# Expert layer, two-token attention, expert layer and their norms: separate programs, or one program over four chunks

## What was changed

The four stages become one block. Six PSUM banks, one bank for all turns (`turn_ps`) and one small one are shared by the stages. The code is unrolled over the chunks. A chunk is now tiles 2c, 2c+1 of both batch rows, so that the pair stage can work on it. `Norm` does a chunk at a time: statistics on DVE, the inverse root on POOL with a power function in place of the reciprocal and ScalarE's square root (6 steps; 15 for the pair stage, whose second norm's variance is worked out from the first's), scales on DVE, turns on PE, copies on ScalarE. `run_flow` inserts the norm of a finished chunk for the next stage into each engine's queue at fixed points of the running stage, and routes half of the tiles at a time. The pair stage's y0 is read from xT, so its copies go; POOL makes y1 - y0 of a chunk at once. All weights of the three stages and of the recurrence are loaded at the block's start. The sums and products are otherwise the same.

```diff
...
+class Shared:
+    def __init__(self, core, ctx):
+        self.banks = core.psum(ctx, "banks", [P, 6, CW])
+        self.turn_ps = core.psum(ctx, "turn_ps", [P, CW])
+        self.small_ps = core.psum(ctx, "small_ps", [P, CW])
...
+        self.normed = core.sbuf(ctx, "normed", [P, 2, CHUNK, P])
...
+    def wait_empty(self, pe, item):
+        if self.latest:
+            pe.wait_ge(self.turn_copied.sem, self.copied_at[self.latest])
+        self.latest = item
...
+class Norm:
...
+        def inverse_root_of(var, eps, out):
+            then(pool.tensor_scalar(shifted, var, 1.0, eps, ALU.mult, ALU.add))
+            then(pool.tensor_tensor(out, shifted, self.core.minus_half[:, 0:CHUNK], ALU.pow))
+            then(pool.tensor_tensor(spare, out, out, ALU.mult))
+            then(pool.tensor_tensor(spare, spare, shifted, ALU.mult))
+            then(pool.tensor_scalar(spare, spare, -0.5, 1.5, ALU.mult, ALU.add))
+            return pool.tensor_tensor(out, out, spare, ALU.mult)
...
+    def turn(self, pe, c):
+        pe.wait_ge(self.normed_ready.sem, self.normed_ready.at(c + 1))
+        self.shared.wait_empty(pe, ("norm", self.k, c))
+        for j in range(CHUNK):
+            last = pe.transpose(self.shared.turn_ps[:, j * P:(j + 1) * P], self.shared.normed[:, c % 2, j, :],
+                                self.core.ident)
+        last.then_inc(self.shared.turn_filled.sem, 1)
...
+class Experts:
...
+    def step_pe(self, pe, c, before, insert):
+        for m in range(HIDDEN_BLOCKS):
+            n = c * HIDDEN_BLOCKS + m
+            if n + self.UP_AHEAD < CHUNKS * HIDDEN_BLOCKS:
+                self.up(pe, n + self.UP_AHEAD, before)
+            self.down(pe, n, before)
+            if m == 8:
+                insert("turn")
+            if m == 10:
+                insert("route")
+            if m == HIDDEN_BLOCKS - 2:
+                insert("ahead")
...
+    def step_dve(self, dve, c, insert):
+        insert("stats")
+        for e in range(EXPERTS):
+            self.add(dve, c, e)
+            if e == 4:
+                insert("scale")
+            if e == 5:
+                insert("route")
...
+class PairAttention:
+    LATE = True
...
+    def head_pe(self, pe, before):
...
+        last.then_inc(self.vo_ready.sem, 1)
+        self.query(pe, 0, before)
...
+    def step_pe(self, pe, c, before, insert):
+        for r in range(PAIRED):
+            t = c * PAIRED + r
+            dy = self.dy[:, c % 2, r * P:(r + 1) * P]
+            if t:
+                self.query(pe, t, before)
+                if r == 0:
+                    insert("turn")
+                self.half(pe, t - 1, 0)
...
+            self.product(pe, 2, dy, "k", self.k_ready)
+            if t:
+                self.half(pe, t - 1, 1)
...
+            self.product(pe, 4, dy, "v", self.v_ready)
+            if t:
+                self.out(pe, t - 1)
+            if r == 0:
+                insert("route")
+        insert("ahead")
+
+    def tail_pe(self, pe, insert):
+        for half in range(2):
+            self.half(pe, SEQ_TILES - 1, half)
+        insert("turn")
+        self.out(pe, SEQ_TILES - 1)
...
+    def step_act(self, act, c, insert):
...
+            act.copy(self.q[:, :].rearrange("p (b n) -> p b n", b=2), self.shared.banks[:, 0:2, :]).then_inc(self.q_copied.sem, 1)
+            if t and r == 0:
+                insert("turn")
+            if t:
+                self.halves(act, t - 1)
...
+    def step_dve(self, dve, c, insert):
...
+            last.then_inc(self.ctx_ready.sem, 1)
+            if t:
+                self.add(dve, t - 1)
+            if r == 0:
+                insert("stats")
+        insert("scale")
+        insert("route")
...
+def run_flow(core, shared, stages, norms, loads, arrived):
...
+    def stage_turns(k, c):
+        if k == 0 and c == 0:
+            return [(norms[0], 2, None), (norms[0], 3, None)]
+        if c == 0:
+            return [(norms[k], CHUNKS - 1, stages[k - 1])]
+        return [(norms[k + 1], c - 1, stages[k])]
+
+    def turns(k, c):
+        if stages[k].LATE:
+            return stage_turns(k, c - 1) if c else []
+        return stage_turns(k, c)
...
+        @block.sync
+        def _(sp):
+            for dst, src, sem in loads:
+                sp.dma_start(dst, src).then_inc(sem, 16)
+            sp.wait_ge(*arrived)
...
+            norms[0].turn(pe, 0)
+            norms[0].turn(pe, 1)
+            stages[0].head_pe(pe, None)
+            stages[0].route_pe(pe, 0)
+            for k, stage in enumerate(stages):
+                before = stages[k - 1] if k else None
+                for c in range(CHUNKS):
+                    stage.step_pe(pe, c, before, lambda point: insert(k, c, point))
+                stage.tail_pe(pe, lambda point: insert(k, CHUNKS, point))
+            norms[-1].turn(pe, CHUNKS - 1)
...
+            last.wait_final(dve, CHUNKS - 1)
+            norms[-1].stats(dve, CHUNKS - 1)
+            norms[-1].scale(dve, CHUNKS - 1)
...
+                loads = [(moe[:, :], w_moe, ready["moe"].sem), (pair[:, :], w_pair, ready["pair"].sem),
+                         (rec[:, :], w_rec, ready["rec"].sem)]
...
-        experts()
-        pair()
-        experts()
-        recurrence()
+        experts_pair_experts_recurrence()
...
```

More of the change, by code:

```diff
@@ L83, with __init__ @@
 class Count:
-    def __init__(self, handle):
+    def __init__(self, handle, before=0):
         self.sem = handle
-        self.before = 0
+        self.before = before
     def at(self, n):
@@ L119, in semaphore, with counted @@
         return self.counts[name]
+    def counted(self, name, total):
+        count = self.semaphore(name)
+        now = Count(count.sem, count.before)
+        count.passed(total)
+        return now
 def field(tile, places, name):
@@ L152, in _ @@
             dve.memset(core.twos[:, :], 2.0)
+            dve.memset(core.minus_half[:, :], -0.5)
     loaded.passed(16 * len(loads))
@@ new lines, in top_two_of_half, with then @@
+def top_two_of_half(dve, step, done, scores, rank, picks, best, work):
+    tiles = ROUTE_TILES
+    wide = [P, tiles, EXPERTS]
+    left, equal, order = work
+    n = [done]
+    def then(ins):
+        ins.then_inc(step.sem, 1)
+        n[0] += 1
+        dve.wait_ge(step.sem, step.at(n[0]))
+    here = scores
+    for i in range(2):
+        top = best[:, i, :]
+        then(dve.tensor_reduce(top, here, AX.X, ALU.max))
+        then(dve.tensor_tensor(equal, here, top[:, :, None].to_broadcast(wide), ALU.is_equal))
+        then(dve.tensor_tensor(equal, equal, rank[:, None, :].to_broadcast(wide), ALU.mult))
+        then(dve.tensor_reduce(order, equal, AX.X, ALU.max))
+        then(dve.tensor_tensor(picks[:, i, :, :], equal, order[:, :, None].to_broadcast(wide), ALU.is_equal))
+        if i == 0:
+            then(dve.scalar_tensor_tensor(left, picks[:, 0, :, :], -4.0, scores, ALU.mult, ALU.add))
+            here = left
+    return n[0]
@@ L2296, in recurrence @@
-        def recurrence():
-            with ExitStack() as inner:
-                xT = core.sbuf(inner, "xT", [P, TOKENS])
-                rec = core.sbuf(inner, "rec", [P, W_REC_W])
-                stage_norm(core, x, 1e-5, xT=xT, loads=[(rec[:, :], w_rec)], stats=core.stats)
+                shared = Shared(core, inner)
+                moe = core.sbuf(inner, "w_moe", [P, W_MOE_W])
+                pair = core.sbuf(inner, "w_pair", [P, W_PAIR_W])
+                ready = {name: core.counted(f"{name}_weights_loaded", 16) for name in ("moe", "pair", "rec")}
@@ new lines, in experts_pair_experts @@
+                loaded = {name: (count.sem, count.at(16)) for name, count in ready.items()}
+                xT = [core.sbuf(inner, f"xT_{i}", [P, TOKENS]) for i in range(2)]
+                affine = (field(pair, W_PAIR, "ln_scale"), field(pair, W_PAIR, "ln_bias"))
+                norms = [Norm(core, inner, shared, 0, xT[0], 1e-5, taken=core.stats),
+                         Norm(core, inner, shared, 1, xT[1], 1e-5, 1e-6, affine, loaded["pair"]),
+                         Norm(core, inner, shared, 2, xT[0], 1e-5),
+                         Norm(core, inner, shared, 3, xT_rec, 1e-5, by_batch=True)]
@@ new lines, in experts_pair_experts @@
+                buffers = [core.sbuf(inner, name, [P, Experts.BUF, CW]) for name in ("relu", "square")]
+                stages = [Experts(core, inner, shared, norms[0], moe, loaded["moe"], buffers),
+                          PairAttention(core, inner, shared, norms[1], pair, loaded["pair"]),
+                          Experts(core, inner, shared, norms[2], moe, loaded["moe"], buffers)]
+                loads = [(moe[:, :], w_moe, ready["moe"].sem), (pair[:, :], w_pair, ready["pair"].sem),
+                         (rec[:, :], w_rec, ready["rec"].sem)]
@@ L2301, in recurrence, with experts_pair_experts_recurrence @@
+                run_flow(core, shared, stages, norms, loads, loaded["rec"])
+        def experts_pair_experts_recurrence():
```

(4 more changed lines are left out.)

807 lines of the change are left out of this document (470 added, 337 removed).

## The computation

```python
x = x + _L0_attn_a_ref(_layernorm(x, axis=-1), ...)   # attention over 1024 tokens, rotary
x = x + _L0_ffn_ref(_layernorm(x, axis=-1), L0_ffn_router_w, L0_ffn_w1, L0_ffn_w2)
x = x + _L0_attn_b_ref(_layernorm(x, axis=-1), L0_attn_b_ln_scale, L0_attn_b_ln_bias, L0_attn_b_qkv_kernel, L0_attn_b_out_kernel)
x = x + _L0_ffn_ref(_layernorm(x, axis=-1), L0_ffn_router_w, L0_ffn_w1, L0_ffn_w2)
x = x + _L1_attn_a_ref(_layernorm(x, axis=-1), ...)   # recurrence
...
# _L0_ffn_ref: eight experts, four of width 128 and four of 256
probs = jax.nn.sigmoid(xf @ router_w.T)
topw, sel = jax.lax.top_k(probs, 2)
topw = topw / (topw.sum(-1, keepdims=True) + 1e-20)
h = jnp.square(jax.nn.relu(jnp.einsum('td,edw->tew', xf, W1e)))
out = jnp.einsum('ted,te->td', jnp.einsum('tew,ewd->ted', h, W2e), combine)   # combine: topw at sel, else 0
# _L0_attn_b_ref: a second norm (eps 1e-6, scale, bias), 16 heads of 64,
# causal attention over the first axis, which has length 2 here (the "sequence" is the batch)
logits = jnp.einsum('qbhd,kbhd->bhqk', q, k) * scale
ctx = jnp.einsum('bhqk,kbhd->qbhd', jax.nn.softmax(jnp.where(causal, logits, -1e10), axis=-1), v)
return jnp.einsum('sbk,kh->sbh', ctx, out_kernel)
```

## Where the time went without the edit

| | us |
|---|---|
| three runs | 1148.51, 1149.41, 1148.20 |
| median | 1148.51 |
| the profiled execution | 1149.3 |
| its span, from the first to the last instruction | 1147.6 |
| PE busy | 954.1 (83%) |
| DVE busy | 703.4 (61%) |
| ACT busy | 601.8 (52%) |
| POOL busy | 130.9 (11%) |
| mean granted PE clock | 0.883 of full speed |

### One profiled run, no edit

The page is one execution under the profiler, slowest core; times in us unless marked ns, Lnnn a source line. Parts: engine busy times, 40 slices in busy tenths (PEclk is TensorE's granted clock), DMA queues, the critical chain, the costliest instruction groups (busy, mean ns, idle before and its releaser), DMA issues. The chain is left out here.

```text
span 1147.6 us, 18882 instructions
## 1 busy us (share of the span) xinstructions
PE 954.1 (83%) x6684; PEld 489.2 (43%) x6684; DVE 703.4 (61%) x1538; ACT 601.8 (52%) x1143; POOL 130.9 (11%) x244
## 2 busy tenths in 40 slices
PE   4326999999969993898899778985699999996898
PEld 2212333332237772465677534543233333323554
DVE  4968999995053446475544574334889999503432
ACT  1222488778825762322477543335167877883333
POOL 0130122212100000000000010002022222211000
PEclk9655799999988996898799897998579999988899
DMA  3031111100010002000100000004411110000000
GB/s 96 28 115 52 30 57 30 30 3 2 1 56 1 0 1 92 1 0 3 53 0 0 10 19 15 0 0 115 116 30 48 40 29 3 3 1 33 1 9 27
DMA packets 22563, 33.03 MB, mean 29 GB/s; under 512 B 5824, under 2 KB 14400, under 8 KB 22080
## 3 DMA queue, kind: packets, MB, share of 16 engines
q1 hardware_dynamic: 22488, 32.04, 9.7%
HBM read 24.29 MB, written 7.34 MB: 28 GB/s over the span
## 5 line engine op out<-in xcount | busy, mean ns | idle before, releaser
L1162 ACT ACTIVATE probs<-score_ps 128x512 f32<-128x512 f32 (+2 forms) x640 | 310.4, 571 | 75.2 <-PE score_ps L1050 73.0
L1113 DVE TENSOR_REDUCE negmax<-side_ps 128x2 f32<-128x1024 f32 (+3 forms) x256 | 285.5, 1169 | 24.5 <-PE side_ps L1015 23.4
L1050 PE MATMUL score_ps<-q_stack,k_stack 54*128 54x512 bf16 (+3 forms) x768 | 168.6, 347 | 7.2 <-ACT probs L1162 3.4
L1073 PE MATMUL sums_ps<-probs,v_tok 128*9 128x512 f32 (+3 forms) x1536 | 163.7, 506 | 2.3 <-ACT sums L1152 2.2
L1015 PE MATMUL side_ps<-k_stack,q_stack 54*128 54x512 bf16 (+3 forms) x768 | 142.0, 370 | 9.8 <-DVE negmax L1113 8.7
L1527 DVE SCALAR_TENSOR_TENSOR x<-out_ps,share,x 128x128 f32 x256 | 72.1, 344 | 85.9 <-PE out_ps L1452 83.3
L1452 PEld LDWEIGHTS out_ps<-moe,square 128*128 128x128 f32 x768 | 100.2, 191 | 44.0 <-issue 42.5
L1200 POOL TENSOR_SCALAR_AFFINE_SELECT probs<-probs 128x512 f32<-128x512 f32 (+1 forms) x120 | 78.8, 672 | 287.1 <-ACT probs L1162 280.5
L1441 PE MATMUL hidden_ps<-xT,moe 128*128 (+1 forms) x192 | 101.4, 615 | 0.2
L1452 PE MATMUL out_ps<-moe,square 128*128 128x128 f32 x768 | 100.6, 275 | 0.0
L1050 PEld LDWEIGHTS score_ps<-q_stack,k_stack 54*128 54x128 bf16 x768 | 55.1, 96 | 97.2 <-ACT probs L1162 76.4
(11 more groups left out here) (202 smaller groups left out, 1230.7 us busy)
## 6 DMA issues: line engine op xcount, KB each, us to landing
moe<-w_moe SPq DMA_DIRECT2D x2, 1540.0 KB, 6.9
parts_rot<-parts SPq DMA_DIRECT2D x4, 768.0 KB, 3.7
parts_ali<-parts SPq DMA_DIRECT2D x4, 768.0 KB, 5.9
w_pair<-w_pair SPq DMA_DIRECT2D x1, 2561.0 KB, 9.4
w_lora<-w_lora SPq DMA_DIRECT2D x2, 906.0 KB, 4.7
q_stack<-parts_rot SPq DMA_DIRECT2D x16, 96.0 KB
k_stack<-parts_rot SPq DMA_DIRECT2D x16, 96.0 KB
q_stack<-parts_ali SPq DMA_DIRECT2D x16, 96.0 KB
```

What stands on the lines that cost most here:

```text
L1050: last = pe.matmul(score_slot(m)[:, at:at + b - a], k_stack[own(s), first + kt * P:first + (kt + 1) * P], q_stack[own(s), first + a:first ...
L1073: last = pe.matmul(sums_ps[j * SLOT:j * SLOT + DH + 1, a - half * CW:b - half * CW], v_tok[:, g * GROUP + j, kt, :], probs[:, (g * N + i) ...
L1113: last = dve.tensor_reduce(negmax[:, :, pair, first:first + step * (len(segments) - 1) + 1:step], bank[:, :, 0:len(segments) * n_keys * P] ...
L1162: act.activation(probs[:, u % PROBS_RING, j, 0:w], score_slot(m)[:, 0:w], ACT.Exp).then_inc(exp_done.sem, 1)
```

## Forecast, written ahead of the run

PE bounds the layers and pair stage, the joints are waiting chains; joints give 59.2, steady pieces take 27.6 back. 31.6 off the profiled 1149.3 is 1117.7, forecast 1117 since that run stood 0.8 above the median; range 1106 to 1129.

## Timing with the edit

The kernel now needs 3.1% less time.

The kernel after takes **1114.98 us** (median; 1110.01 to 1115.93), where the kernel before, beside it, took 1148.96: a ratio of 0.9692, with a 95% interval of 0.9665 to 0.9719, or 34.0 us less. In a second comparison it took 1112.99 (ratio 0.9698, 0.9685 to 0.9710). The forecast was 1117, in a range of 1106 to 1129.

The account below looks back on a forecast made before the run.

Parts of the forecast that it names:

- Pieces 2, 3 and 6: First expert layer's rest 78.2 to 86.9, way to first turned context 36.9 to 7.7, second layer's rest 78.2 to 81.9.
- Rival D: Expert layers: inserts hold the clock down, a block takes 3.47 instead of 1.75 us; 48 such blocks give 1199; chance 0.03.
- Piece 4, the waits: Seven pair-stage tiles, 59.9 to 75.1 in all: a turn before the transposed context in three tiles costs 2.75 each, 8.4 together.
- Piece 4, the clock: Pair stage's three tiles with a turn: lower clock after each wait, 0 to 1.7 us each, 1.7 taken, 5.1 together.
- Piece 1: Head, from the first attention's projection to the first expert layer's third down product: 24.2 becomes 20.7 us.
- Piece 5: From the pair stage's last context to the second expert layer's third down product: 33.2 becomes 11.1 us.
- piece 7: Tail, from the second layer's last down product to the recurrence's first matmul: 11.7 becomes 7.3 us.
- Rival A: Pair stage, head logits and output product: the clock stays up, 8 us less, 1109; chance 0.22.
- Rival B: Head: loads share the queue evenly, first weights land after 13.8 instead of 6.9 us, 1124; chance 0.10.
- Rival C: Head: POOL is slow to start its root, 5.7 us more there, 1123; chance 0.13.
- The signs: Profile after: third down product 3.5 us earlier, low clock behind waits in three tiles, tail 7 to 8 us.

Follow-up runs that it names:

- experiment 1: Against the kernel after, the pair stage's turn goes behind its tile's output product, the logits' first half one tile later: 1101.71 us, ratio 0.9589 to the kernel before.
- experiment 2: Against the kernel after, POOL computes the power of each norm root twice: 1117.43 us.
- experiment 5: On experiment 1's kernel, the roots of the head's first two chunks and last chunk on DVE and ScalarE, logits between the first two up products: 1102.62 us.
- experiment 6: On experiment 5's kernel, unused products keep PE busy in its waits in head, tile 1 and ahead of the last turn: 1097.44 us, ratio 0.9560 to the kernel before.

## Looking back

### Why the prediction was right, and where it was not

The direction, the size of the joints and the new wait came out as worked out; two kinds of terms were mis-sized, the clock and POOL's power. That the median lies only 2 to 4 below 1117 is in part luck: the traced sum is 7.3 below the forecast one, and no execution near the median was traced.

- **Pieces 2, 3 and 6** are within 0.2: the inserts cost PE their own time and little more. The stall for two turns in one bank, taken as 1.0, was 0.77. Rival D (the inserts hold the clock low in the layers) is excluded by the clock of 1.00 in both layers.
- **Piece 4, the waits.** "2.75 each, with the affine copy 0.2 longer once, 8.4" measured 3.15 + 2.64 + 2.63 = 8.4, and experiment 1, which takes them away, brought back all but the turns. The logits, 1.75, took 1.8.
- **Piece 4, the clock: the term that failed.** "The price is 0 to 1.7 each; I take 1.7 [...]: 5.1." In both traces it was 1.7 once, in tile 6, and nothing in tiles 2 and 4, and the 1.7 that the kernel before lost behind its first transpose (59.9 holds it) was not lost again. That is 3.4 + 1.7 of the 5.2. What decides between the two outcomes stays open: the waits of tiles 4 and 6 are equal.
- **Piece 1** was 2.2 too long, for reasons that partly cancel. Its terms as named add up to 20.4 and not 20.7. The logits were set at 3.5 and took 1.85, since the clock was up; with the power twice and with the other roots they did take 3.42, so either value occurs. The first two up products, set at 3.4, took 2.7, and the load landed in 6.3 instead of 6.9. Against that the prediction had the weights as the bound of the first up product, with POOL's root 2 us ahead; the root was the bound, as experiment 2 shows. Routing took 4.2 for 4.3.
- **Piece 5**: the output product ran at the higher clock (1.95 for its 16 passes, 2.2 with the other four instead of the 3.3 taken as the middle): 1.1 of the 1.3.
- **POOL: mis-sized.** The power was taken at 0.22, "as the operand has 4 columns"; it takes 1.01. The taken end was the wrong one, and the other bound, 1.06, was near. A root is 2.45 instead of 1.8: 0.65 of piece 7, the turn at the lower clock with its copy, 1.7 instead of 1.4, most of the rest; the terms of that piece as named add up to 7.5 and not 7.3. The layers hid the power.
- **Rival A** (the clock stays up, 1109) describes the traced executions, at 1110, better than the forecast does: head and output product at the higher clock, one fall out of three. The medians, 1113 and 1115, lie between the two.
- **Rival B** is excluded: the first load landed after 6.3 us, the second after 12.0, one after the other.
- **Rival C**: the first root began 0.46 after the aggregates had started, without a pause, and its first power took 1.02, the second 1.01. The Trainium skill's "GPSIMD Engine Reference", section 2.1, Instruction dispatch, has some 6 us for the first call of a freshly loaded kernel; no trace here shows such a cost at POOL's first root. POOL did slow the head, but by its power: 2 x 0.8, of which at most 1.3 counts, since the weights landed at 340.4.
- **The signs.** The third down product came 5.7 earlier after the projection and not 3.5, and the tail took 8.4 and not 7 to 8. The two waits ahead of the turned context were there in all three tiles, the low clock behind them in one.

### What to carry to other kernels

Work that is hidden by chunks beside a bound engine costs that engine only its own inserts, so place each insert where what it waits for has long been done: the same turn cost 2.6 to 3.2 us ahead of the transposes and 0.45 behind the output product. Earlier data in a stretch where PE was idle can be worth nothing while the clock is low, as in experiment 5; look at the granted clock before shortening such a chain, and where PE only waits, products without use that end before the wait does can hold the clock, as in experiment 6, where the weights and DVE set the head and not these products. An operation with no row in the profile deserves its upper bound in a chain that nothing covers.

### What was not expected of the hardware

- POOL's power takes 1.01 us on 128x4 and 2.90 on 128x16, about 0.16 per column more, while its multiplication takes 0.20 and 0.22. In the kernel before, shift, square root on ScalarE, reciprocal and refinement of 16 columns took 1.6 together.
- Equal waits had different outcomes: 1.08 + 0.77 idle left the clock at 1.00 in tile 4 and at 0.57 in tile 6 of the same trace, and in the second trace tile 6 alone fell again (0.64); and the 2.34 ahead of the first context was followed by the lower clock in one of the eight traces of the changed kernels in which that wait was not filled, as were the 2.36 of the kernel before.
